# Weights in two transfers, VectorE for the first and last batches, and dispatch by batch

## The edit

- The first transfer of the weights holds the identity, q0, k0 and bq0; a second one the rest. TensorE and ScalarE start after the first; ScalarE makes a copy of one column ahead of its first real one. VectorE's and GpSimd's waits for the constants ahead of A are gone.
- The four fold products stand behind the first batch's query and key products, and VectorE's part behind the statistics of batches 0 and 1.
- In C1, batch 0 is normalised by VectorE (GpSimd only forms rstd, between the first and the second gather); in A, the last batch of the gate is.
- At the end of A, place(B - 3) comes ahead of the last two outputs, the gate's steps of the last two batches are interleaved, and GpSimd dispatches batches B - 3 to B - 1 after forming rstd2.
- In X1 the load of the second unit's weights comes after the first unit's rows.

```diff
@@ -49,13 +49,13 @@
 
 WCOL = {}
 at = 0
-for name, width in (("q0", D), ("k0", D), ("v0", D), ("o0", D), ("g0", E0), ("q1", D), ("k1", D), ("v1", D),
-                    ("qh", D), ("kh", D), ("vh", D), ("oh", D), ("ident", D), ("gauss", S), ("bq0", 1), ("bk0", 1),
-                    ("bv0", 1),
-                    ("bvh", 1)):
+for name, width in (("ident", D), ("q0", D), ("k0", D), ("bq0", 1),
+                    ("v0", D), ("o0", D), ("g0", E0), ("q1", D), ("k1", D), ("v1", D), ("qh", D), ("kh", D), ("vh", D),
+                    ("oh", D), ("gauss", S), ("bk0", 1), ("bv0", 1), ("bvh", 1)):
     WCOL[name] = (at, at + width)
     at += width
 WTOT = at
+WFIRST = WCOL["bq0"][1]
 
 RCOL = {}
 at = 0
@@ -212,6 +212,7 @@
 
         READY = 7
         consts = sem("consts_loaded")
+        first_weights = sem("first_weights_loaded")
         ready = sem("constants_set")
 
         class Line:
@@ -423,16 +424,26 @@
 
             transposes(0, True)
             queries_keys(0, True)
+            if gated:
+                pe.wait_ge(consts, 48)
+                nc.tensor.matmul(bank[7][:, 0:D], W("bvh").broadcast_to([P, P]), W("oh"), start=True, stop=True)
+                nc.tensor.matmul(bank[7][:, D:2 * D], W("q1"), W("k1"), start=True, stop=True).then_inc(C1["fold_ps"], 1)
+                nc.tensor.matmul(bank[5][:, 0:D], W("v0"), W("o0"), start=True, stop=True)
+                nc.tensor.matmul(bank[5][:, D:2 * D], W("bv0").broadcast_to([P, P]), W("o0"), start=True, stop=True
+                                 ).then_inc(A["wvo_ps"], 1)
             scores(0, 0, True)
             scores(0, 1, True)
             values(0)
             each(B, body)
             if gated:
-                for b in (B - 2, B - 1):
-                    pe.wait_ge(GL["lg"], b)
-                    gate_turn(b)
-                    gate_logits(b)
-                    gate_ranks(b)
+                pe.wait_ge(GL["lg"], B - 2)
+                gate_turn(B - 2)
+                gate_logits(B - 2)
+                pe.wait_ge(GL["lg"], B - 1)
+                gate_turn(B - 1)
+                gate_ranks(B - 2)
+                gate_logits(B - 1)
+                gate_ranks(B - 1)
 
         def one_head_act(act, s, bq, bv):
             gated = bv is not None
@@ -504,9 +515,10 @@
             q_copy(0)
             each(B, body)
             if gated:
-                for b in (B - 2, B - 1):
-                    gate_turned(b)
-                    gate_exp(b)
+                gate_turned(B - 2)
+                gate_turned(B - 1)
+                gate_exp(B - 2)
+                gate_exp(B - 1)
 
         def one_head_dve(v, s, bk, mask):
             gated = mask is not None
@@ -636,23 +648,48 @@
 
             if gated:
                 nc.vector.memset(ohs[:, 0, :], 0.0).then_inc(GL["ohs"], 1)
-            v.wait_ge(ready, READY)
             statistics(0, True)
+            if not gated:
+                v.wait_ge(s["rstd"], 1)
+                v.wait_ge(s["stats"], 1)
+                for t in range(T):
+                    ins = nc.vector.tensor_scalar(xn[:, t, :], xt(t), mv[:, t, 0:1], rstd[:, t:t + 1],
+                                                  ALU.subtract, ALU.mult)
+                ins.then_inc(s["xn"], 1)
             statistics(1)
-            v.wait_ge(consts, 48)
+            if gated:
+                v.wait_ge(consts, 48)
+                v.wait_ge(C1["fold_ps"], 1)
+                nc.vector.tensor_copy(wqk[:, :], bank[7][:, D:2 * D])
+                nc.vector.tensor_tensor(R("boh"), bank[7][:, 0:D], R("boh"), ALU.add).then_inc(C1["fold"], 1)
+                for k in range(RW - 2 * D):
+                    nc.vector.tensor_scalar(x_rows[:, :, 2 * D + k], R("tile"), float(P), R("place"), ALU.mult, ALU.add
+                                            ).then_inc(C1["ids"], 1)
+                v.wait_ge(A["wvo_ps"], 1)
+                nc.vector.tensor_tensor(R("bo0"), bank[5][:, D:2 * D], R("bo0"), ALU.add)
+                nc.vector.tensor_copy(wvo[:, :], bank[5][:, 0:D]).then_inc(A["wvo"], 1)
             for it in range(B):
                 body(it, it == 0, it < B - 2)
             inverses(B - 1, 1)
+            if gated:
+                place(B - 3)
             final(B - 1, 2)
             final(B - 1, 3)
             if gated:
                 v.wait_ge(GL["xn"], B - 1)
             new_statistics(B - 1)
             if gated:
-                place(B - 3)
-                for b in (B - 2, B - 1):
-                    choice(b)
-                    place(b)
+                v.wait_ge(GL["rstd"], 1)
+                v.wait_ge(s["mv2"], B)
+                for t in range(T):
+                    i = (B - 1) * T + t
+                    ins = nc.vector.tensor_scalar(xt(i, s_all), xt(i), mv2[:, t, 0:1], rstd2[:, t:t + 1],
+                                                  ALU.subtract, ALU.mult)
+                ins.then_inc(GL["xn"], 1)
+                choice(B - 2)
+                place(B - 2)
+                choice(B - 1)
+                place(B - 1)
 
         def one_head_pool(p, s, bo, heads_ready=None):
             def norm(it, first):
@@ -691,26 +728,35 @@
                 for slot in range(NX):
                     p.wait_ge(X0[f"st{slot}"], 16 * (E0 // NX))
                 collect(0)
+                p.wait_ge(s["stats"], 1)
+                lines["gpsimd"](nc.gpsimd.tensor_tensor(var_eps[:, :], mv[:, :, 1], eps[:, 0:T], ALU.add))
+                nc.gpsimd.tensor_tensor(rstd[:, :], var_eps[:, :], neg_half[:, 0:T], ALU.pow).then_inc(s["rstd"], 1)
                 collect(1)
                 for it in range(B):
-                    norm(it, it == 0)
+                    if it > 0:
+                        norm(it, False)
                     if it + 2 < B:
                         collect(it + 2)
                     if it == B - 4:
                         heads_ready()
             else:
-                for it in range(B + 4):
-                    if it < B:
-                        norm(it, it == 0)
-                    if 2 <= it < B + 2:
+                for it in range(B):
+                    norm(it, it == 0)
+                    if it >= 2:
                         gate_rows(it - 2)
                     if it == 0:
                         p.wait_ge(A["wvo"], 1)
-                    if it < B:
-                        nc.gpsimd.tensor_tensor(x4(it), x4(it), bo.unsqueeze(1).broadcast_to([P, T, D]), ALU.add
-                                                ).then_inc(s["xb"], 1)
+                    nc.gpsimd.tensor_tensor(x4(it), x4(it), bo.unsqueeze(1).broadcast_to([P, T, D]), ALU.add
+                                            ).then_inc(s["xb"], 1)
                     if it >= 4:
                         dispatch(it - 4)
+                gate_rows(B - 2)
+                dispatch(B - 4)
+                p.wait_ge(s["mv2"], B)
+                lines["gpsimd"](nc.gpsimd.tensor_tensor(var2[:, :], mv2[:, :, 1], eps[:, 0:T], ALU.add))
+                nc.gpsimd.tensor_tensor(rstd2[:, :], var2[:, :], neg_half[:, 0:T], ALU.pow).then_inc(GL["rstd"], 1)
+                for b in (B - 3, B - 2, B - 1):
+                    dispatch(b)
 
 
         ranks = bank[0][:, P:P + T * E0].rearrange("p (t e) -> p t e", t=T)
@@ -1334,12 +1380,10 @@
 
             sp.wait_ge(F["e_of"], 1)
             weights(0)
-            weights(1)
             sp.wait_ge(F["off"], 1)
             sp.wait_ge(F["disp"], 16 * NT)
             rows(0)
-            rows(1)
-            for u in range(2, NX):
+            for u in range(1, NX):
                 weights(u)
                 rows(u)
             for u in range(NX, U1):
@@ -1525,8 +1569,10 @@
 
         @block.scalar
         def _(act):
-            act.dma_start(w_all[:, :], w_in).then_inc(consts, 16)
-            act.wait_ge(consts, 48)
+            act.dma_start(w_all[:, 0:WFIRST], w_in[:, 0:WFIRST]).then_inc(first_weights, 16)
+            act.dma_start(w_all[:, WFIRST:], w_in[:, WFIRST:]).then_inc(consts, 16)
+            act.wait_ge(first_weights, 16)
+            nc.scalar.copy(rinv[:, 0:1], W("bq0"))
             one_head_act(act, A, W("bq0"), W("bv0"))
             first_act(act, X0)
             one_head_act(act, C1, 0.0, None)
@@ -1538,16 +1584,6 @@
             lines["vector"] = Line(v, sem("vector_done"))
             nc.vector.memset(rg[:, :, :, 0:2 * D], 0.0).then_inc(ready, 1)
             nc.vector.memset(rg[:, :, :, 2 * D:], float(PAD)).then_inc(ready, 1)
-            v.wait_ge(consts, 48)
-            v.wait_ge(C1["fold_ps"], 1)
-            nc.vector.tensor_copy(wqk[:, :], bank[7][:, D:2 * D])
-            nc.vector.tensor_tensor(R("boh"), bank[7][:, 0:D], R("boh"), ALU.add).then_inc(C1["fold"], 1)
-            for k in range(RW - 2 * D):
-                nc.vector.tensor_scalar(x_rows[:, :, 2 * D + k], R("tile"), float(P), R("place"), ALU.mult, ALU.add
-                                        ).then_inc(C1["ids"], 1)
```

(11 more changed lines are left out.)

## What the kernel has to compute

```python
x = x + attn0(layernorm(x))    # one head, Q/K/V/O with biases, scores / sqrt(128) * gaussian mask, softmax
x = x + ffn0(layernorm(x))     # top-1 gate over 16 experts, 256 slots each, 128 -> 512 -> 128, relu, times gate
x = x + attn1(layernorm(x))    # one head, q k^T / sqrt(128), softmax, no output product
x = x + ffn1(layernorm(x))     # 16-head attention, layernorm, 1 of 4 experts (128 -> 512 -> 128), layernorm
```

## The kernel as it stood

| | before |
|---|---|
| median of 3 | 847.69 us (847.59 to 849.35) |
| profiled execution | 848.89 us, span 847.1 us |
| mean granted TensorE clock | 0.922 |
| PE / DVE / ACT / POOL busy | 83% / 69% / 58% / 47% of the span |
| chain that ended last | PE 46%, DVE 25%, issue 11%, ACT 7%, POOL 6%, DMA 3% |

### Profiler output for the unedited kernel

One profiled execution on the slowest core, in us unless ns is written; L12 is line 12 of the kernel. 1 busy time (PEld: TensorE's weight loads), 2 busy tenths in 40 slices (PEclk: granted clock), 3 DMA queues, 4 the chain that ended last, 5 costly groups with the idle time before them and its releaser, 6 DMA issues.

```text
span 847.1 us, 15729 instructions
## 1 busy us (share of the span) xinstructions
PE 700.4 (83%) x5688; PEld 421.2 (50%) x5688; DVE 580.6 (69%) x1330; ACT 490.2 (58%) x1070; POOL 393.9 (47%) x423
## 2 busy tenths in 40 slices
PE   2999987299829999689999989998999888099980
PEld 1567666189817777433434333333333233078880
DVE  2467777333326764789898989998999992437772
ACT  0454453033206556269888878888898886046650
POOL 5265676800077756240434338351834242217774
PEclk9999999599959999869999999999999998579995
DMA  4899000147511002022213013110403111257850
GB/s 163 339 418 375 13 13 26 46 130 234 147 38 25 17 6 51 1 51 32 58 16 61 14 38 89 38 39 14 113 14 58 33 44 33 91 155 235 238 162 21
DMA packets 82013, 78.11 MB, mean 92 GB/s; under 512 B 54789, under 2 KB 72190, under 8 KB 79376
## 3 DMA queue, kind: packets, MB, share of 16 engines
q1 hardware_dynamic: 76992, 66.22, 26.9%
q0 software_dynamic: 4800, 9.82, 3.6%
q10 hardware_dynamic: 144, 1.06, 0.4%
HBM read 33.95 MB, written 31.68 MB: 77 GB/s over the span
## 4 chain that ended last, share of the span: by engine, by line
PE 46%; DVE 25%; issue 11%; ACT 7%; POOL 6%; DMA 3%; POOLq 0%; SPq 0%; ACTq 0%; DVEq 0%
DVE qrows L1070 16%; PE psum L936 7%; PE psum L365 6%; PE psum L388 6%; ACT shared L1023 5%; PE psum L922 4%; PE psum L756 3%; PE psum L768 3%; POOL out L1496 3%; PE psum L375 3%; PE psum L320 2%; PE psum L352 1%; PE psum L959 1%; PE psum L911 1%; PE psum L964 1%
## 5 line engine op out<-in xcount | busy, mean ns | idle before, releaser
L1070 DVE TENSOR_REDUCE qrows<-psum 128x2 f16<-128x1024 f32 x256 | 297.0, 1221 | 22.6 <-PE psum L911 21.3
L1023 ACT ACTIVATE shared<-psum 128x512 f32<-128x512 f32 x512 | 268.7, 602 | 52.9 <-PE psum L922 49.3
L936 PE MATMUL psum<-shared,vh 128*32 128x256 f32 x2048 | 162.2, 396 | 0.0
L922 PE MATMUL psum<-qs,ks 32*128 32x512 f16 x512 | 141.9, 390 | 3.5 <-ACT shared L1023 3.4
L911 PE MATMUL psum<-ks,qs 32*128 32x512 f16 x512 | 101.7, 398 | 11.9 <-DVE qrows L1070 11.3
L922 PEld LDWEIGHTS psum<-qs,ks 32*128 32x128 f16 x512 | 40.7, 91 | 113.0 <-ACT shared L1023 75.4
L472 ACT ACTIVATE pr<-psum,nmax 128x512 f32<-128x512 f32 x64 | 44.0, 687 | 78.4 <-DVE nmax L571 77.2
L388 PEld LDWEIGHTS psum<-vv,pr 128*128 128x128 f32 x512 | 64.4, 192 | 16.3 <-issue 14.4
L1241 POOL TENSOR_TENSOR qT<-qT,r_all 128x512 f32<-128x512 f32 x7 | 8.9, 1274 | 131.0 <-ACT qT L1029 131.0
L388 PE MATMUL psum<-vv,pr 128*128 128x128 f32 x512 | 69.0, 278 | 0.0
L936 PEld LDWEIGHTS psum<-shared,vh 128*32 128x32 f32 x2048 | 42.8, 109 | 52.3 <-issue 36.5
(11 more groups left out here) (224 smaller groups left out, 1262.9 us busy)
## 6 DMA issues: line engine op xcount, KB each, us to landing
shared<-experts SPq DMA_DIRECT2D x35, 578.0 KB, 4.6
slots<-rg SPq DMA_DIRECT2D x17, 1040.0 KB, 27.3
rg<-slots SPq DMA_DIRECT2D x19, 260.0 KB, 3.2
x_rows<-x SPq DMA_DIRECT2D x8, 256.0 KB, 2.9
slots<-rg SPq DMA_DIRECT2D x2, 1024.0 KB, 6.4
rg<-slots SPq DMA_DIRECT2D x16, 128.0 KB, 2.5
expert_rows<-yo SPq DMA_DIRECT2D x16, 128.0 KB, 4.2
w_all<-weights ACTq DMA_DIRECT2D x1, 1034.0 KB, 5.5
```

Of the source, the lines that this page charges most:

```text
L922: nc.tensor.matmul(x, ks[rows, n // G % 2, n % G, c, :], qs2[rows, n % 2, :], start=True, stop=True).then_inc(s["t_full"], 1)
L936: ins = nc.tensor.matmul(MIX[32 * j:32 * j + 32, part], vh[:, n // G % 2, at:at + 32], ptm[:, m % 4, j, part], start=(n % 2 == 0 and c == ...
L1023: ins = nc.scalar.activation(ptm[:, m % 4, k % 4, :], x, ACT.Exp, scale=SCALE_H)
L1070: return nc.vector.tensor_reduce(qrows[:, n // G % 2, n % G, t, 32 * j + 24:32 * j + 57:32], pair, AX, ALU.max, negate=True)
```

## On the chip

Faster: a run takes 1.5% less time than it did.

| | before | after |
|---|---|---|
| median | 848.52 us (847.59 to 849.48, 4 runs) | 833.87 us (833.52 to 838.42, 4 runs) |
| profiled execution | 848.89 us, span 847.1 us | 833.52 us, span 831.7 us |
| mean granted TensorE clock | 0.922 | 0.931 |

The ratio is 0.9854, with a 95% interval of 0.9831 to 0.9876. The changed kernel is 14.6 us faster; 842.4 us were forecast, with 839.8 to 845.0 as the range. So the direction was right and the size was not. Three of the changed kernel's four runs took 833.52 to 833.93 us at a mean granted clock of 0.928 to 0.931; the fourth took 838.42 us at 0.923. The median stands for the first three.

What follows compares the result with a forecast made beforehand. Chains through small operations were taken to set the pace where the change acts, with TensorE waiting. The sum was 847.7 - 3.3 - 1.5 - 0.5 = 842.4 us, range 839.8 to 845.0.

Steps and rivals of the forecast that it cites:

- the start: Kernel start: statistics about 4.8 us earlier, table load out, 6.1 in all; 2.8 us given back to fold products; net -3.3.
- the load order: Last expert stage: one early weight load lost, 4.6 us to landing, arriving before the second unit needs it: 0.
- The end of the first attention stage: GpSimd's row stores: subtraction and multiplication leave, -2.1; waiting about 0.6 for the last batch's statistics; net -1.5 us.
- the table load: Kernel start: ScalarE's first copy waited 1.28 us for its table; a small copy ahead takes that out.
- the folds: Kernel start: fold products and their copies, 2.8 us, now stand before the key copy, so the scores wait for them.
- Second one-head stage: Normalised batch some 2.1 us earlier, but second gather later; third batch's rows at about 256.2; net -0.5 us.
- The strongest way to slower: TensorE's granted clock rising a batch later, near the first scores: some 9 us more, about 851 us; slower 0.05.

## Afterwards

### Why the prediction was wrong in its size

The forecast was 842.4 us, 5.3 less than before; measured were 14.6 less. The main cause of the measured gain is the earlier first batch: with the start changed alone the kernel takes 841.64 us against 848.04. The second is the order of the last experts' loads, 844.77 us alone against 848.04, of which 1.85 us are the earlier release of the rows and the rest an earlier rise of the clock. Two steps of the forecast failed: the start was forecast at 3.3 us and gave 5.8, and the load order was forecast at nothing and gave 1.8. The end of the first attention stage gave 1.6 us more. The remainder is mostly TensorE's granted clock, whose dips and rises came at moments that favoured the changed kernel; as far as the runs show, that part is luck.

- **Start, forecast -3.3 us: mis-sized.** The step that failed was to let the statistics begin when the first batch of x had landed in the old trace, 6.79 us, 4.8 us earlier than they did. They began at 4.86, 6.7 earlier, because x itself landed sooner: its transfer shares the DMA engines with the weights, and the weights' first transfer was now small (192.5 KB, where one of 1,034 KB stood). With the weights in one transfer again x landed at 6.65 us and TensorE began 1.8 us later. The Trainium skill's page "DMA: Bandwidth & Descriptors", section "Queues, rings and completion order", states that each DMA engine takes its queues in turn, packet by packet; the trace agrees, with x 1.9 us sooner once the weights moved their 1.06 MB in 288 packets instead of 144, the first half of them small. The other terms were nearly right: the table load gave 1.28 us, and the key copy waits 2.35 us for the folds (15.42 to 17.77), where 2.8 were set. Together -6.7 - 1.3 + 2.35 give -5.65; measured were 5.8 us at the first key copy (17.77 instead of 23.55).
- **End of the first attention stage, forecast -1.5 us: right.** Two GpSimd passes of 1.04 us were to go and a wait of 0.6 us to come. Measured were -1.6 us and a wait of 0.62, with VectorE's pass at 1.29 us beside the indirect stores and not ahead of them. In every trace with this part of the change the end of the stage is 1.5 to 1.6 us shorter than in every trace without it.
- **Second one-head stage, forecast -0.5 us: right in kind, a little too good.** The first row maximum came 1.0 us earlier in the stage; the third batch's rows then made VectorE wait 1.57 us, and by the end of the stage 0.2 us are left. From the experts to the last transposes of the heads the changed kernel is 0.6 us slower than before; which edit that belongs to, if any, no run shows.
- **Last experts' load order, forecast 0: the step failed.** The load was judged by when its weights are needed, and not by what it shares the DMA engines with. It ran while the last indirect stores were landing, and those release the rows. From the last store to the first rows took 6.33 us with two loads and 4.51 with one; with the order changed alone it took 4.48, and with it put back in the changed kernel 6.10.
- **The clock: seen only as a danger, and put at nothing in the sum.** The strongest way to slower was a clock that rises later; it went the other way. The first scores took 1.8 us less, the last 83 us of the heads had no dip, 2.3, and the clock rose earlier in the last experts, 2.2: together 6.4 of the 15.4 us between the profiled spans. No run ties any of the three to the edits alone. The first is missing when the same start stands alone (scores 3.07 us). The second is missing when the changed kernel runs 2.7 us later (83.33 us instead of 80.79 for that stretch, and a median of 841.37). The third is there to 1.7 us with the old load order (15.63 us for the first units, 17.37 before and 15.15 after), though all five traces with the new order have it and only one of three with the old. And the changed kernel itself did not always have this luck: its fourth run took 838.42 us at a mean granted clock of 0.923, the others 833.52 to 833.93 at 0.928 to 0.931. The Trainium skill's page "TensorE: Matmul & The Clock Gate", section "Part 1: The HAM clock gate (the "warmup" mystery)", states that the clock gate's watch runs on freely and does not restart with a kernel. The runs here agree that the moment counts: the same instructions, moved by 2.7 us, met a dip that they had escaped.

What the edits themselves give, then, is the sum of the four stretches that they act on, the start, the end of the first attention stage, the middle of the run and the barrier ahead of the last experts: -5.8 - 1.6 + 0.6 - 1.8 = -8.6 us in the profiled pair. With 8.6 the forecast would have been 839.1 us, just under the range, and the clock carried the kernel from there to 833.87. That split is worked out from one profile of each kernel. Why the dips come at all, with TensorE busy 1.66 of the 2 us ahead of one, no run shows; it stays open. It stays open too how a longer series of runs would split.

### What to carry to other kernels

When a wait on a landed transfer is taken as the new start of a chain, ask what shared the DMA engines with that transfer: splitting the large neighbour can bring it forward by itself. The same holds at a barrier on small indirect stores: a prefetch that nobody needs yet, issued among them, delays the release. And before a difference of a few microseconds is put down to an edit, cut both traces at the same instructions, read the granted clock of the stretches that the edit does not touch, and move the whole kernel by a few microseconds as a control.

### What the hardware showed unexpectedly

- The granted clock falls to 0.50 in the midst of busy stretches, mostly for about 3 us, and for about 7 when the fold products were put first (80 to 88 us). Before, it happened at 711 us, with TensorE busy 2.00 of 2 us in that window; 32 products took 3.58 us instead of 2.01.
- A delay of 2.7 us on GpSimd at the start cost 7.5 us of the median. An order of the fold products that brought the first scores 3.0 us forward gained nothing: its four runs took 835.66 to 837.40 us, inside the 833.52 to 838.42 of the changed kernel.
- Two loads of 578 KB instead of one stretched the time from the last of four indirect stores to the release from 4.45 to 4.59 us (five traces) to 6.10 to 6.48 us (three traces).
